# The joined ternary stage of a two-layer transformer kernel with its order written out block by block, and two bank pairs exchanged

**Profiler page.** The page is one execution under the profiler, slowest core; times in us unless marked ns, Lnnn a source line. Parts: engine busy times, 40 slices in busy tenths (PEclk is TensorE's granted clock), DMA queues, the critical chain, the costliest instruction groups (busy, mean ns, idle before and its releaser), DMA issues.

```text
span 1126.0 us, 20813 instructions
## 1 busy us (share of the span) xinstructions
PE 1036.6 (92%) x8679; PEld 733.8 (65%) x8679; DVE 534.3 (47%) x1245; ACT 461.4 (41%) x715; POOL 268.2 (24%) x409
## 2 busy tenths in 40 slices
PE   7998965998999999999999999888999999999997
PEld 4655643554456666666765665666677668999996
DVE  5577687886347778753324313766321223300000
ACT  6767544665345555544123225555212222122220
POOL 3023201010113334324023100455511102222211
PEclk9999986999999999999999999999999999999999
DMA  8600000000051000000000011000710317755510
GB/s 254 84 2 2 1 1 1 1 1 1 1 134 17 2 2 3 2 2 1 1 0 1 1 49 45 3 2 2 224 38 1 113 38 271 258 172 196 172 56 1
DMA packets 55359, 60.56 MB, mean 54 GB/s; under 512 B 23603, under 2 KB 47071, under 8 KB 55266
## 3 DMA queue, kind: packets, MB, share of 16 engines
q1 hardware_dynamic: 52322, 52.93, 15.5%
q0 software_dynamic: 2944, 6.30, 1.8%
HBM read 54.76 MB, written 7.21 MB: 55 GB/s over the span
## 4 chain that ended last, share of the span: by engine, by line
PE 74%; DVE 17%; ACT 5%; issue 2%; DMA 1%; SPq 1%; POOL 0%; DVEq 0%; POOLq 0%
PE ps L1676 15%; DVE small L782 12%; PE ps L1895 10%; PE ps L2037 7%; PE ps L2050 7%; PE ps L1814 5%; PE ps L1554 4%; PE ps L1535 4%; PE ps L1713 3%; PE ps L1816 2%; PE ps L1970 2%; PE ps L1545 2%; PE ps L1532 2%; PE ps L1470 2%; ACT r_a L1219 2%
## 5 line engine op out<-in xcount | busy, mean ns | idle before, releaser
L782 DVE TENSOR_REDUCE small<-ps 128x16 f32<-128x1920 f32 (+1 forms) x64 | 142.3, 2224 | 70.4 <-PE ps L1535 50.1
L1676 PE MATMUL ps<-r_w,r_k 128*128 128x256 f32 x512 | 113.2, 381 | 2.5 <-ACT r_k L1371 2.5
L1895 PE MATMUL ps<-r_a,r_w 128*128 128x512 f32 x256 | 112.1, 594 | 3.1 <-ACT r_a L1289 3.1
L1676 PEld LDWEIGHTS ps<-r_w,r_k 128*128 128x128 f32 x512 | 96.4, 190 | 18.6 <-issue 4.4
L1583 PE MATMUL ps<-r_a,onesf 128*32 128x256 f32 (+1 forms) x768 | 81.3, 385 | 8.2 <-ACT r_a L1208 8.2
L2037 PE MATMUL ps<-r_a,w_block 128*128 128x128 f32 x736 | 86.4, 275 | 1.1 <-ACT r_a L1432 0.7
L1895 PEld LDWEIGHTS ps<-r_a,r_w 128*128 128x128 f32 x256 | 48.2, 190 | 60.2 <-issue 56.0
L2037 PEld LDWEIGHTS ps<-r_a,w_block 128*128 128x128 f32 x736 | 85.6, 192 | 2.6 <-ACT r_a L1432 1.0
L1371 ACT ACTIVATE r_k<-ps,pvec 128x512 f32<-128x512 f32 x64 | 44.0, 687 | 100.6 <-PE ps L1895 100.6
L2050 PE MATMUL ps<-w_all,r_a 128*128 x368 | 83.2, 379 | 0.2 <-issue 0.2
L1440 ACT ACTIVATE r_a<-ps 128x512 f32<-128x512 f32 x46 | 27.5, 597 | 129.3 <-PE ps L2037 117.9
(11 more groups left out here) (265 smaller groups left out, 1773.4 us busy)
## 6 DMA issues: line engine op xcount, KB each, us to landing
w_block<-in_L_ffn_W SPq DMA_DIRECT2D x23, 1024.0 KB
w_all<-in_L_ffn_W SPq DMA_DIRECT2D x8, 1024.0 KB, 9.2
r_w<-in_L_xattn_a_li_w SPq DMA_DIRECT2D x4, 1024.0 KB, 7.3
x_rows<-x_all SPq DMA_DIRECT2D x4, 512.0 KB, 3.0
x_rows<-r_a SPq DMA_DIRECT2D x4, 512.0 KB, 3.0
x_all<-in_x SPq DMA_DIRECT2D x3, 512.0 KB, 6.1
y_all<-in_L_ffn_w_gate SPq DMA_DIRECT2D x1, 1024.0 KB, 8.8
y_all<-in_L_ffn_w_up SPq DMA_DIRECT2D x1, 1024.0 KB, 11.2
```

Source lines behind the costliest of these rows:

```text
L782: step(dve.tensor_reduce(nm.rearrange("p (j s) -> p j s", j=4), src, AX.X, ALU.max, negate=True))
L1676: ins_ = pe.matmul(o[:, t // 2, (t % 2) * D:(t % 2 + 1) * D], src[:, c, t * P:(t + 1) * P], w[:, c, :], start=(c == 0), stop=(c == chunks ...
L1895: ins_ = pe.matmul(o, LI[a]["li2"][:, c, m * P:(m + 1) * P], FT3[:, c, :], start=(c == 0), stop=(c == KC - 1))
```

**Old kernel.**

| what | value |
|---|---|
| median time of three runs | 1122.9 us |
| the profiled execution: time, span | 1127.73 us, 1126.0 us |
| PE busy | 1036.6 us (92%) |
| DVE busy | 534.3 us (47%) |
| ACT busy | 461.4 us (41%) |
| POOL busy | 268.2 us (24%) |
| chain that ended last, by engine | PE 74%, DVE 17%, ACT 5%, issue 2% |

**Computes.**

```python
# L0: attention output, then the ternary feed-forward net
return concat @ Wo + bo
...
def _act_quant(x):
    scale = 127.0 / jnp.clip(jnp.max(jnp.abs(x), axis=-1, keepdims=True), 1e-05)
    xq = jnp.clip(jnp.round(x * scale), -128.0, 127.0) / scale
...
gate = jax.nn.silu(_bitlinear(x, w_gate))
up = _bitlinear(x, w_up)
return _bitlinear(gate * up, w_down)
...
# L1: layer norm, then q, k and v of a1, each from a layer norm of x
x = _ln(xx, ln1_g, ln1_b)
...
q = jnp.einsum('bsc,hcd->bhsd', xn, wq)
k = jnp.einsum('btc,hcd->bhtd', yn, wk)
v = jnp.einsum('btc,hcd->bhtd', yn, wv)
```

**Patch.** The loops over the pairs are replaced by one list of calls for each of PE, DVE and ACT, in which every pair has an order of its own. `gated` (DVE), `silu` (ACT) and `gate_up` (PE) now stand for one half j and not for both; the hidden quantization is a block by itself (`hidden_quant`); the front quantization of a pair is cut in `front_apply`, `front_scales` and `front_quant`; the first layer norm in `gain`, `bias` and `normed_stats`. The order of the `rstd` blocks on POOL follows. The output projection of p = 2 takes banks 4 and 5, that of p = 3 banks 6 and 7, which the waits follow. `output(3)` and `attended_sum(3)` stand further down their lists. The instructions themselves and their sizes stay. The removed loops are the ones printed above, and parts of the new lists are left out below.

```diff
         def wo_banks(p):
-            return ps[:, 0:2, :] if p < 2 else ps[:, 6:8, :] if p == 2 else ps[:, 4:6, :]
+            return ps[:, 0:2, :] if p < 2 else ps[:, 4:6, :] if p == 2 else ps[:, 6:8, :]
...
+def gated(p, i, j):
     g = PT_TILES * p + i
+    dve.wait_ge(sem["silu_done"], 2 * g + j + 1)
+    if g >= 2 and j == 0:
+        dve.wait_ge(sem["n2_ready"], g - 1)
+    dve.scalar_tensor_tensor(HH[g % 2][:, j * 512:(j + 1) * 512], bank(0, 2 * j + 1), sa(SUT + 4 * (p % 2) + i, 1), SG[:, j, :],
+                             ALU.mult, ALU.mult).then_inc(sem["hh_done"], 1)
+
+def hidden_quant(p, i):
...
+front_apply(0, kf0)
+front_scales(0)
+front_quant(0)
 attended_sum(1)
+kf1 = front_stats(1)
+gated(0, 0, 0)
+front_apply(1, kf1)
+gated(0, 0, 1)
+front_scales(1)
+gated(0, 1, 0)
+gated(0, 1, 1)
+hidden_quant(0, 0)
 attended_sum(2)
+hidden_quant(0, 1)
+gated(0, 2, 0)
+gated(0, 2, 1)
+down_sum(0, 0)
+hidden_quant(0, 2)
+gated(0, 3, 0)
+gated(0, 3, 1)
+front_quant(1)
+down_sum(0, 1)
+hidden_quant(0, 3)
+kf2 = front_stats(2)
+gated(1, 0, 0)
+gated(1, 0, 1)
+down_sum(0, 2)
+hidden_quant(1, 0)
+down_sum(0, 3)
+gated(1, 1, 0)
+ko0 = output_stats(0)
+gain(0, ko0)
+gated(1, 1, 1)
+bias(0, ko0)
+gated(1, 2, 0)
+kn0 = normed_stats(0)
+attended_sum(3)
+second_norm(0, kn0)
+gated(1, 2, 1)
+front_apply(2, kf2)
+hidden_quant(1, 1)
+down_sum(1, 0)
+hidden_quant(1, 2)
+front_scales(2)
...
+gated(3, 3, 0)
+gated(3, 3, 1)
+down_sum(3, 1)
+hidden_quant(3, 3)
+down_sum(3, 2)
+down_sum(3, 3)
+ko3 = output_stats(3)
+gain(3, ko3)
+bias(3, ko3)
+kn3 = normed_stats(3)
+second_norm(3, kn3)
...
+table(ACT.Silu)
+weights_copy(0)
+weights_copy(1)
 input_copy(0)
 
 act.wait_ge(sem["oT_ready"], L0_UNITS)
+silu(0, 0, 0)
+silu(0, 0, 1)
+weights_copy(2)
+silu(0, 1, 0)
+silu(0, 1, 1)
+whole(0, 0)
+silu(0, 2, 0)
+silu(0, 2, 1)
+whole_copy(0, 0)
+whole(0, 1)
+whole_copy(0, 1)
+silu(0, 3, 0)
+silu(0, 3, 1)
+whole(0, 2)
+whole_copy(0, 2)
+input_copy(1)
+silu(1, 0, 0)
+whole(0, 3)
+silu(1, 0, 1)
+whole_copy(0, 3)
+silu(1, 1, 0)
+silu(1, 1, 1)
+silu(1, 2, 0)
+whole(1, 0)
+whole_copy(1, 0)
+silu(1, 2, 1)
+silu(1, 3, 0)
+a1_input(0, "x")
+a1_input(0, "y")
+silu(1, 3, 1)
+whole(1, 1)
+project_copy(0, 0)
+whole_copy(1, 1)
...
+project_copy(2, 10)
+a1_input(3, "x")
+project_copy(2, 11)
+project_copy(3, 0)
+project_copy(3, 1)
+a1_input(3, "y")
+project_copy(3, 2)
...
-        pe.wait_ge(sem["ternT_ready"], 2 * p)
+        pe.wait_ge(sem["ternT_ready"], 6)
...
-        pe.wait_ge(sem["wo_used"], NP)
+        pe.wait_ge(sem["wo_used"], NP - 1)
...
+    else:
+        pe.wait_ge(sem["wo_used"], NP)
...
+ternary_transposes(0)
+output(1)
+ternary_transposes(1)
+input_transposes(0)
+
+pe.wait_ge(sem["wo_used"], 2)
+gate_up(0, 0, 0)
+gate_up(0, 0, 1)
+
+pe.wait_ge(sem["os_ready"], L0_UNITS)
+ternary_transposes(2)
+gate_up(0, 1, 0)
+gate_up(0, 1, 1)
+output(2)
+gate_up(0, 2, 0)
+gate_up(0, 2, 1)
+hidden_transposes(0, 0)
+down(0, 0)
+gate_up(0, 3, 0)
+hidden_transposes(0, 1)
+gate_up(0, 3, 1)
+hidden_transposes(0, 2)
+down(0, 1)
+input_transposes(1)
+gate_up(1, 0, 0)
+gate_up(1, 0, 1)
+down(0, 2)
+hidden_transposes(0, 3)
+gate_up(1, 1, 0)
+down(0, 3)
+output(3)
+gate_up(1, 1, 1)
+gate_up(1, 2, 0)
+gate_up(1, 2, 1)
+gate_up(1, 3, 0)
+hidden_transposes(1, 0)
+a1_transposes(0)
+gate_up(1, 3, 1)
+down(1, 0)
 pe.wait_ge(sem["a1_loaded"], 16 * 3 * KC)
+project(0, 0)
+hidden_transposes(1, 1)
+project(0, 1)
+project(0, 2)
+hidden_transposes(1, 2)
+down(1, 1)
+input_transposes(2)
+project(0, 3)
...
+down(3, 2)
+hidden_transposes(3, 3)
+project(2, 4)
+down(3, 3)
+project(2, 5)
+project(2, 6)
+project(2, 7)
+project(2, 8)
+project(2, 9)
+project(2, 10)
+a1_transposes(3)
+project(2, 11)
+project(3, 0)
+project(3, 1)
+project(3, 2)
+project(3, 3)
+project(3, 4)
+project(3, 5)
 
 pe.wait_ge(sem["c_ftx_ready"], NP)
+pe.wait_ge(sem["c_fty_ready"], NP)
 scores(FIRST["a1"])
+project(3, 6)
+project(3, 7)
+project(3, 8)
+project(3, 9)
+project(3, 10)
+project(3, 11)
```

More of the change, by code:

```diff
@@ L564, in _ @@
                         pool.tensor_tensor(X[p], X[p], bv("L0_xattn_bo"), ALU.add).then_inc(sem["xbo_ready"], 1)
[L567 to L572, removed]
+                rstd()
+                rstd()
+                rstd(twice=True)
+                rstd()
+                rstd()
+                rstd(twice=True)
+                rstd()
+                rstd(twice=True)
+                rstd()
+                rstd(twice=True)
+                rstd()
                 def causal(n, h):
@@ L717, in apply, with gained_mean @@
                     return ins_
-                def gained(tmp, dst, src, k, n):
-                    g, b = (bvec[:, BC.index(f"L1_xattn_{n}_{e}"), :] for e in ("g", "b"))
+                def gained_mean(tmp, src, k, n):
+                    g = bvec[:, BC.index(f"L1_xattn_{n}_g"), :]
                     dve.wait_ge(sem["var_ready"], k + 1)
@@ L725, in gained, with gained_root @@
                     step(ins_)
+                def gained_root(tmp, dst, k, n):
+                    b = bvec[:, BC.index(f"L1_xattn_{n}_b"), :]
                     dve.wait_ge(sem["rstd_ready"], k + 1)
@@ L729, in gained @@
                     step(ins_)
+                def gained(tmp, dst, src, k, n):
+                    gained_mean(tmp, src, k, n)
+                    gained_root(tmp, dst, k, n)
                 dve.wait_ge(sem["const_ready"], 1)
@@ L875, in front_stats, with front_apply, front_scales @@
                     return stats(X[p])
-                def front_quant(p, k):
+                def front_apply(p, k):
                     step(apply(XHB, X[p], k))
+                def front_scales(p):
                     quant_scales(XHB, sa(AM, 4), sa(SU, 4), sa(SC, 4))
@@ L885, in front_quant @@
                     dve.tensor_scalar(N1, XHB, -MAGIC, 127.0, ALU.add, ALU.min).then_inc(sem["n1_ready"], 1)
-                def gated(p, i):
+                def gated(p, i, j):
                     g = PT_TILES * p + i
[L889 to L894, removed]
+                    dve.wait_ge(sem["silu_done"], 2 * g + j + 1)
[4 more added lines that the diff above has]
+                def hidden_quant(p, i):
+                    g = PT_TILES * p + i
                     dve.wait_ge(sem["hh_done"], 2 * g + 2)
@@ L907, in output_stats, with gain, bias, normed_stats @@
                     return stats(X[p])
-                def first_norm(p, k):
+                def gain(p, k):
                     if p >= 1:
                         dve.wait_ge(sem["c_xT_done"], p)
-                    gained(XHC, Y[p], X[p], k, "ln1")
+                    gained_mean(XHC, X[p], k, "ln1")
+                def bias(p, k):
+                    gained_root(XHC, Y[p], k, "ln1")
+                def normed_stats(p):
                     return stats(Y[p])
@@ L918, in front_first @@
                 def front_first():
[L919 removed]
+                    nonlocal kf0
                     attended_sum(0)
[L921 to L923 removed]
+                    kf0 = front_stats(0)
+                kf0 = None
                 attention("L0", rounding, front_first)
[L927 removed]
+                front_apply(0, kf0)
+                front_scales(0)
+                front_quant(0)
                 attended_sum(1)
[L929 removed]
@@ L930, in _ @@
[L930 to L950, removed]
@@ new lines, in _ @@
+                ko0 = output_stats(0)
[12 more added lines that the diff above has]
+                front_scales(2)
+                front_quant(2)
@@ new lines, in _ @@
+                gated(1, 3, 0)
+                gated(1, 3, 1)
+                down_sum(1, 1)
+                hidden_quant(1, 3)
+                kf3 = front_stats(3)
+                gated(2, 0, 0)
+                gated(2, 0, 1)
+                front_apply(3, kf3)
+                hidden_quant(2, 0)
+                gated(2, 1, 0)
+                gated(2, 1, 1)
+                down_sum(1, 2)
+                hidden_quant(2, 1)
+                down_sum(1, 3)
+                ko1 = output_stats(1)
@@ new lines, in _ @@
+                gain(1, ko1)
+                gated(2, 2, 0)
+                bias(1, ko1)
+                gated(2, 2, 1)
+                kn1 = normed_stats(1)
+                hidden_quant(2, 2)
+                second_norm(1, kn1)
+                down_sum(2, 0)
+                front_scales(3)
+                front_quant(3)
+                down_sum(2, 1)
+                gated(2, 3, 0)
+                gated(2, 3, 1)
+                hidden_quant(2, 3)
+                down_sum(2, 2)
+                gated(3, 0, 0)
@@ new lines, in _ @@
+                gated(3, 0, 1)
+                hidden_quant(3, 0)
+                down_sum(2, 3)
+                gated(3, 1, 0)
+                gated(3, 1, 1)
+                hidden_quant(3, 1)
+                ko2 = output_stats(2)
+                gated(3, 2, 0)
+                gain(2, ko2)
+                bias(2, ko2)
+                kn2 = normed_stats(2)
+                second_norm(2, kn2)
```

(266 more changed lines are left out.)

13 lines of the change are left out of this document (1 added, 12 removed).

**Estimate beforehand.** The prediction took DVE to pace the stage until pair 0's first layer norm is done, and PE to bound it from the first projection on; 1122.9 - 8 - 2 + 1 gave 1114 us, range 1105 to 1121 us.

**Effect.** Run time went down by 1.0%.

The changed kernel takes 1113.36 us (median of four runs, 1112.15 to 1114.03) against 1123.64 us before (four runs, 1122.15 to 1127.29). The ratio is 0.9896, with a 95% interval of 0.9877 to 0.9915: faster by 10.3 us.

A forecast was written before the change was run, and what follows sets the result against it.

The forecast's parts named there:

- The front: Up to pair 0's second layer norm: 8 of DVE's 12.6 us idle time goes, moving the first projection up; -8 us.
- The gap near 280 us: PE's 3.2 us wait from 270 to 290 us: a deeper stock of projections closes about 2 us; -2 us.
- New stalls: In-order lists stall anew, and pair 1's down and transposes now stand behind the first projection; +1 us.
- The other side: Front gains nothing, three later pairs meet stalls like the 3.2 us one: about 1129 us; slower by over 0.5%: 0.09.

**Why the prediction was right.**

The forecast was 1114 us, a range of 1105 to 1121 us, from a sum of -8 us (idle time of VectorE in the front), -2 us (the gap of TensorE near 280 us) and +1 us (new stalls). The time measured is 1113.36 us, 10.3 us faster than the kernel before (1123.64 us).

**The main cause.** The time came from waits of the in-order engines upon each other up to the first layer norm of pair 0, and from a second such wait at the last pair. Up to that norm VectorE paces the stage. It was busy there for 44.4 us and idle for 12.6 of 57 us; in the new order it is busy for 42.2 and idle for 3.8 of 46 us, and the norm is done at 182.1 instead of 192.9 us. With the new order in this part alone, and the old behind it, the kernel was 4.2 us faster (ratio 0.9963); with the new order up to the norm of pair 1 it was 6.2 us faster (0.9943); with the whole change 10.3 us. The traces of these kernels show the norm of pair 0 at 181.7, 180.3 and 182.1 us. The new order behind the first norm alone, with the old in front, gave 1.2 us (0.9980). The exchange of the bank pairs was never timed apart from the new front.

**The front, forecast at -8 us.** The step held in kind: VectorE's idle time shrank by 8.8 us, where 8 of 12.6 us had been taken without a working for the 8. It failed in one point: the prediction had VectorE's work up to the norm at about the same, and it fell by about 2 us, since the new list leaves the hidden quantization of pair 1's second tile and the first sum of pair 1 behind the norm. The two together are the -10.8 us of the norm in the traces. They lean on one execution of the kernel before: three executions with the old front reached the norm at 189.8, 192.4 and 192.9 us (VectorE idle for 9.6 us in the first of them), three with the new one at 180.3, 181.7 and 182.1 us, so any pair of them gives 8 to 13 us. The 10.3 us of the medians, less the 3.2 us of the last pair (next step), leave 7 us. That -8 us came so near is in part luck.

**The gap near 280 us, forecast at -2 us.** It was larger. From the transposes of pair 2 to the end of the stage the old order took 55.6 us and the new takes 52.4: -3.2 us. Of this 1.8 us are idle time, as forecast, and 1.4 us are matmuls that no longer run at a lower clock (the mean granted clock of the stretch was 0.97 and is 1.00). With the new order up to the norm of pair 1 and the old from there, the kernel was slower than the changed one by 4 to 5 us; its 2.9 us of waiting were followed by 2.1 us more for 20 matmuls at a lower clock. The prediction had counted the idle time of the gap and not what follows it. The last pair's order by itself, on the old front, gave 2.2 us in the medians, with an interval that includes nothing.

**New stalls, forecast at +1 us.** Between the transposes of pair 0 and those of pair 2 the kernel took 73.5 us before and takes 73.6 us after: none, net. The stalls were there to be had: with the new front joined to the old order right behind it, TensorE stood idle for 1.6 and 1.1 us at the join, and the first projection came 9.6 us behind the transposes and not 4.9. This is most of why the new front alone gave 4.2 us and the rest alone 1.2 us, but both 10.3.

**What the prediction left out: the clock.** It read the clock of 0.81 and gave it no term; it put all of VectorE's idle time on the order of the lists. With the order of before untouched, and 83 matmuls more in the waits of TensorE, the granted clock there went to 1.00, VectorE's idle time to 7.5 us, the norm of pair 0 to 187.1 us, and the kernel was 3.7 us faster (0.9965). In the changed kernel 25 such matmuls, which took the clock from 148 us to the norm from 0.95 to 1.00, gave no gain that can be told from noise (1112.29 against 1113.36 us); none of them stood in its waits ahead of that, where the clock stayed low (0.72). So about a third of the gain was open to either remedy, and the order seems to have taken most of it along: in the profiles, 7.6 of 13.9 us of the stage are idle time of TensorE and 6.3 us are busy time at the low level of the clock. The forecast of -8 us came out although this mechanism was missing, since the idle time of VectorE, which it was counted from, contains the clock's share.

**The other side** of the forecast, that the front gains nothing because the latency between the engines at the low clock sets its length, did not come: the longest such wait of VectorE, 3.9 us for the last down block of pair 0, is gone, since that block now stands behind 4 matmuls of the next `gate_up` and not 8, and all of them run at full clock. Nor did the later pairs meet new stalls.

What stays open is the exact split. The parts measured alone and together differ from a plain sum by about 5 us, the join explains most of it in the traces, and each part has an interval of about 2 us on either side.

**What to carry to other kernels.**

Where several in-order lists feed each other, find the engine that paces each part, and count its idle time there, not that of the busiest engine of the whole kernel: this is what an order can give back. Put ready work of the pacing engine in front of a block that waits for an answer, leave behind it what the next stage does not need yet, give the answering engine little to do first, and test a new order whole, since half of one can lose at the join what it won. A wait of TensorE also costs what the matmuls behind it take at the lower clock; so price a gap at its idle time and the slow matmuls that follow.

**What the runs showed of the hardware.**

Matmuls that nobody reads made a kernel faster. With 83 of them, of 128 x 512, in TensorE's waits, the granted clock from 136 us to the norm was 1.00 instead of 0.81, and the kernel took 1120.3 instead of 1123.96 us. The Trainium skill, TensorE: Matmul & The Clock Gate, section Part 1: The HAM clock gate, says that the array's clock is set by how busy it has been and knows the two levels 1.2 and 2.4 GHz; the trace agrees, with eight matmuls of 128 x 512 at 3.62 us behind waits (granted clock 0.60 from 170 to 180 us) and at 1.89 us elsewhere.

The time also scattered with the clock. Before, the runs spread over 1120.6 to 1128.3 us, within the same program; the changed kernel kept to 1112.15 to 1114.03 us and the kernel of before with its clock held up to 1117.5 to 1121.2 us. Among 23 runs of the kernel before, timed together, the fastest (1120.71 us) had a mean granted clock of 0.990 over the whole kernel and the slowest (1127.72 us) 0.985; the kernels with the old front and no extra matmuls scattered by 5.4 us and more, those with the new one by 2.8 us and less. The same section of the Trainium skill says that the moment of the change of clock varies from run to run; no run here shows the cause of the scatter itself, only that it shrinks when TensorE stands idle less in the front (14 of 46 us after, 22 of 57 us before).

Profiled executions differ too. With one and the same order of the front, the norm of pair 0 was done at 189.8, 192.4 and 192.9 us, so two traces read alone can overstate a change: here 14.1 us for 10.3.
